# Block states scanned inside the recurrence, paired reciprocals, and batches that multiply by block factors

**Profiler page.** How to read it: one execution, slowest core, us unless ns; L and a number is a source line. 1 busy time by engine, 2 the same in 40 slices (tenths; PEclk the granted TensorE clock), 3 DMA queues, 4 the chain that set the end, 5 groups by cost and what they waited for, 6 DMA issues and landing times. The chain is left out here.

```text
span 1370.0 us, 51284 instructions
## 1 busy us (share of the span) xinstructions
PE 1338.6 (98%) x21228; PEld 899.6 (66%) x21228; DVE 1060.9 (77%) x2716; ACT 797.1 (58%) x2741; POOL 825.6 (60%) x707
## 2 busy tenths in 40 slices
PE   8999999999999999999999999999999999989998
PEld 6556666666666666666666666666666645766776
DVE  5756878787878787878787878787767788999662
ACT  4388475656666666666666666666656634334342
POOL 3155665656556565756565656565646757878673
PEclk9999999999999999999999999999999999999999
DMA  9681141414131413131323222321215354778673
GB/s 371 244 295 37 26 71 26 72 26 72 26 72 26 72 31 67 33 64 35 62 41 57 41 56 41 56 39 27 45 22 101 93 110 121 259 218 287 207 264 123
DMA packets 304297, 134.75 MB, mean 98 GB/s; under 512 B 273073, under 2 KB 275249, under 8 KB 300866
## 3 DMA queue, kind: packets, MB, share of 16 engines
q1 hardware_dynamic: 303600, 131.10, 37.2%
q10 hardware_dynamic: 466, 0.38, 0.1%
HBM read 80.07 MB, written 51.38 MB: 96 GB/s over the span
## 5 line engine op out<-in xcount | busy, mean ns | idle before, releaser
L815 ACT ACTIVATE hs<-pre 128x64 f16<-128x64 f32 x512 | 131.2, 256 | 388.6 <-DVE pre L1611 382.3
L1418 DVE RECIPROCAL gates<-gates 128x64 f32<-128x64 f32 x480 | 244.8, 531 | 0.0
L1625 DVE TENSOR_TENSOR hs<-konst,hs 128x64 f16<-128x64 f32 x512 | 114.7, 224 | 118.5 <-ACT konst L816 118.4
L529 PEld LDWEIGHTS aux<-hs,scanS 128*128 128x128 f16 x4096 | 138.3, 96 | 69.6 <-ACT hs L815 6.5
L529 PEld LDWEIGHTS recb<-hs,scanS 128*128 128x128 f16 x4080 | 137.9, 96 | 69.7 <-ACT hs L815 6.5
L1128 POOL TENSOR_SCALAR hbuf<-hbuf,sup 128x512 f32<-128x512 f32 (+2 forms) x61 | 94.0, 1542 | 131.5 <-ACT hbuf L820 131.5
L529 PE MATMUL aux<-hs,scanS 128*128 128x16 f16 x4096 | 140.4, 169 | 3.9 <-ACT konst L816 1.9
L529 PE MATMUL recb<-hs,scanS 128*128 128x16 f16 x4080 | 139.9, 169 | 1.4 <-ACT hs L815 1.2
L540 PE MATMUL aux<-hs,scanS 128*128 128x32 f16 x4096 | 141.1, 176 | 0.0
L540 PE MATMUL recb<-hs,scanS 128*128 128x32 f16 x4080 | 140.6, 176 | 0.0
L1136 POOL TENSOR_TENSOR gates<-gates 128x512 f32<-128x512 f32 x60 | 76.2, 1269 | 87.9 <-DVE gates L1418 87.9
(11 more groups left out here) (285 smaller groups left out, 3562.8 us busy)
## 6 DMA issues: line engine op xcount, KB each, us to landing
xt<-in_x SPq DMA_DIRECT2D x64, 256.0 KB, 3.9
out<-scanS SPq DMA_DIRECT2D x63, 256.0 KB, 3.0
n_d<-nst SPq DMA_DIRECT2D x60, 256.0 KB, 3.1
x_d<-xt SPq DMA_DIRECT2D x60, 256.0 KB, 4.3
xt<-x_d SPq DMA_DIRECT2D x28, 512.0 KB, 5.7
stage<-in_w SPq DMA_DIRECT2D x11, 1024.0 KB, 7.3
xw<-n_d SPq DMA_DIRECT2D x14, 512.0 KB, 6.0
late<-n_d SPq DMA_DIRECT2D x14, 512.0 KB, 6.3
```

The lines of the kernel that those rows point to most:

```text
L529: nc.tensor.matmul(sums[t % 2][:, m, 0, :], wh_lo[:, k, m * P:(m + 1) * P], hs[:, k, 0, :], start=False, stop=False, skip_group_check=True)
L815: nc.scalar.activation(hs[:, :, 0, :], pre[t % 2][:], ACT.Tanh, scale=unscale).then_inc(s_h, 1)
L1418: nc.vector.reciprocal(piece, piece).then_inc(s_r, n)
L1625: nc.vector.tensor_tensor(hs[:, :, 1, :], hps, hs[:, :, 0, :], ALU.subtract).then_inc(s_hs, 1)
```

**Timings so far.**

| what | us |
|---|---|
| device time, median of 3 runs (lowest, highest) | 1369.32 (1368.58, 1373.5) |
| time of the profiled execution / its span | 1371.97 / 1370.0 |
| busy over the span: TensorE matmuls | 1338.6 (98%) |
| VectorE / ScalarE / GpSimd | 1060.9 / 797.1 / 825.6 |
| stretch 600 to 900 us (recurrence): TensorE / VectorE / ScalarE / GpSimd busy | 300.0 / 240.8 / 192.9 / 181.6 |
| stretch 1180 to 1200 us (batches): TensorE / VectorE / GpSimd busy | 19.4 / 19.0 / 16.4 |
| stretch 1300 to 1320 us (batches): TensorE / VectorE / GpSimd busy | 20.0 / 12.5 / 15.8 |
| recurrence's last step ends, last block's gate matmuls begin | 1103, 1107.7 |

**Computes.**

```python
# layer 2: xw = x @ Wx + b;  h_t = tanh(xw_t + h_{t-1} @ Wh), 512 steps
def layer3(s, h0, W_f, b_f, W_i, b_i, W_h, b_h):            # s: [16, 512, 512]
    forget = sigmoid(einsum('bsd,hd->bsh', s, W_f) + b_f)
    inp    = sigmoid(einsum('bsd,hd->bsh', s, W_i) + b_i)
    gate_sum = forget + inp + EPS
    forget_norm, input_norm = forget / gate_sum, inp / gate_sum
    new_info = input_norm * (einsum('bsd,hd->bsh', s, W_h) + b_h)
    log_ret = log(forget_norm + EPS)
    log_cumprod = cumsum(log_ret, axis=1)
    padded = concatenate([zeros, log_cumprod], axis=1)
    scaling = exp(log_cumprod[:, -1:] - padded[:, :-1])      # product of this and all later forget factors
    hidden = cumsum(scaling * new_info, axis=1)
    return hidden + exp(log_cumprod) * h0[:, None]
# layer 4: x + x @ (base + A_b B_b^T), a rank-8 matrix for each batch, made from cond
```

**Patch.** Within a block the new info is now scanned along time on VectorE, with the forget factors of the step before as multipliers (ScalarE copies them beside each other), inside the recurrence; the new info stays in its PSUM bank for that, and the bank is free after the scan. The last state of each block is carried to the next through GpSimd (`carried`). The suffix product multiplies the scanned states, so that a batch needs one multiplication of each block by its factor for later blocks (`ahead`, in PSUM) where it had a multiplication on GpSimd and a scan over 512 steps. Reciprocals are taken of the product of two halves of a tile (4 pieces of 64 columns for each chunk where there were 8), and GpSimd multiplies by the other half. The tables that place the side work are redone, and three fillers that keep the clock become four.

```diff
-PIECES = 8
-PW = TOK // PIECES
+PIECES = 4
+PAIRED = TOK // 2
+PW = PAIRED // PIECES
...
+DVE_EARLY = {4: [("k", 1, 0)], 5: [("k", 1, 1)], 6: [("k", 2, 0)], 7: [("k", 2, 1)], 8: [("k", 3, 0)], 9: [("k", 3, 1)],
+             10: [("a", 3)], 11: [("zr", 0)], 14: [("e", 0)], 18: [("e", 1)], 22: [("k", 0, 0)], 24: [("e", 2)], 29: [("e", 3)], 31: [("k", 0, 1)]}
+DVE_LATE = {0: [("n", 2)], 1: [("v", 2, 0), ("n", 3)], 2: [("v", 2, 1), ("v", 3, 0)], 3: [("v", 3, 1)], 4: [("p", 1, 0)], 5: [("p", 1, 1)],
+            6: [("p", 2, 0)], 7: [("p", 2, 1)], 8: [("p", 3, 0)], 9: [("p", 3, 1)], 10: [("b", 0)], 11: [("z", 0)], 12: [("x1", 0), ("y", 0)],
+            13: [("s", 0)], 14: [("r", 0, 0), ("r", 0, 1)], 15: [("r", 0, 2), ("r", 0, 3)], 16: [("x1", 1)], 17: [("s", 1), ("b", 1)],
+            18: [("r", 1, 0), ("r", 1, 1)], 19: [("r", 1, 2), ("r", 1, 3)], 20: [("x1", 2), ("n", 0)], 21: [("v", 0, 0)], 22: [("v", 0, 1), ("p", 0, 0)],
+            23: [("s", 2), ("b", 2)], 24: [("r", 2, 0), ("r", 2, 1)], 25: [("r", 2, 2), ("r", 2, 3)], 26: [("x1", 3), ("n", 1)],
+            27: [("v", 1, 0), ("v", 1, 1)], 28: [("s", 3)], 29: [("r", 3, 0), ("r", 3, 1)], 30: [("r", 3, 2), ("r", 3, 3)], 31: [("p", 0, 1)]}
...
-REST_PRODUCT, REST_LATER = rest_at(4), rest_at(9)
+REST_PRODUCT, REST_LATER = rest_at(1), rest_at(9)
...
-            return {"x": s_xw, "f": s_gs, "i": s_is, "c": s_n}[kind]
+        def emptied(kind, n):
+
+            return {"x": s_xw, "f": s_gs, "i": s_is, "c": s_V}[kind], n * (2 if kind == "c" else 1)
+
+        def swept(m, h):
+
+            return 2 * C * (NBLK - 1) + rank(m, h)
...
-                            keep_clock_wide(3)
+                                pe.wait_ge(*emptied("f", C * (j - 1)))
+                            keep_clock_wide(4)
...
             def forget_share(b, m):
                 act.wait_ge(s_fr, C * b + m + 1)
                 if b:
+                    act.wait_ge(s_cr, C * (b - 1) + m + 1)
                     act.wait_ge(s_S, 4 * (C * (b - 1) + m + 1))
                     act.wait_ge(s_P, 2 * (C * (b - 1) + m + 1))
                 else:
                     act.wait_ge(s_zero, 2)
                 nc.scalar.activation(gst[:, m, :, 1:SEG], fbuf[:, m % 2, :].rearrange("p (b t) -> p b t", t=TS), ACT.Copy, bias=EPS2).then_inc(s_g, 1)
+                act.wait_ge(s_g, C * b + m + 1)
+                nc.scalar.copy(rbuf[:, m % 2, :].rearrange("p (b t) -> p b t", t=TS), gst[:, m, :, 0:TS]).then_inc(s_gp, 1)
...
                 act.wait_ge(s_S, 4 * (C * (last - 1) + m + 1))
                 act.wait_ge(s_P, 2 * (C * (last - 1) + m + 1))
                 nc.scalar.activation(gst[:, m, group[h], 1:SEG], flast[m][:, side[h]].rearrange("p (b t) -> p b t", t=TS),
                                      ACT.Copy, bias=EPS2).then_inc(s_g, 1)
+                act.wait_ge(s_in, final(m, h))
+                act.wait_ge(s_g, final(m, h))
+                nc.scalar.copy(rlast[m][:, side[h]].rearrange("p (b t) -> p b t", t=TS), gst[:, m, group[h], 0:TS]).then_inc(s_gp, 1)
...
             def shares(b, m):
                 pool.wait_ge(s_r, PIECES * (C * b + m + 1))
-                nc.gpsimd.tensor_tensor(ibuf[:, m % 2, :], ibuf[:, m % 2, :], rbuf[:, m % 2, :], ALU.mult).then_inc(s_in, 1)
-                nc.gpsimd.tensor_tensor(fbuf[:, m % 2, :], fbuf[:, m % 2, :], rbuf[:, m % 2, :], ALU.mult).then_inc(s_fr, 1)
+                if C * b + m:
+                    pool.wait_ge(s_fr, C * b + m)
+                for e in range(2):
+                    nc.gpsimd.tensor_tensor(shared[:, e * PAIRED:(e + 1) * PAIRED], paired[m % 2],
+                                            rbuf[:, m % 2, (1 - e) * PAIRED:(2 - e) * PAIRED], ALU.mult).then_inc(s_rr, 1)
+                pool.wait_ge(s_rr, 2 * (C * b + m + 1))
+                nc.gpsimd.tensor_tensor(ibuf[:, m % 2, :], ibuf[:, m % 2, :], shared, ALU.mult).then_inc(s_in, 1)
+                nc.gpsimd.tensor_tensor(fbuf[:, m % 2, :], fbuf[:, m % 2, :], shared, ALU.mult).then_inc(s_fr, 1)
+
+            def carry_out(b, m):
+                pool.wait_ge(s_V, 2 * (C * b + m + 1))
+                nc.gpsimd.tensor_tensor(carried[:, m, :], nst[:, m, :].rearrange("p (b t) -> p b t", t=TS)[:, :, TS - 1],
+                                        gst[:, m, :, TS], ALU.mult).then_inc(s_cr, 1)
...
             def suffix_share(b, m):
-                pool.wait_ge(s_n, C * b + m + 1)
+                pool.wait_ge(s_cr, C * b + m + 1)
                 pool.wait_ge(s_S, 4 * (C * b + m + 1))
...
             j = NBLK - 1
             add_h(j, 0)
-            suffix_share(j - 2, 3)
+            add_P(j - 2, 3)
             pool.wait_ge(s_xat, 1)
             nc.gpsimd.tensor_tensor(ident[:], ident[:], ident[:], ALU.add).then_inc(s_id, 1)
             pool.wait_ge(s_xbh, 1)
             nc.gpsimd.tensor_tensor(xbl.bitcast(F32R), xbraw, xbh, ALU.subtract).then_inc(s_xbl, 1)
+            shares(j - 1, 0)
+            suffix_share(j - 2, 3)
             pool.wait_ge(d_base, 16)
             pool.wait_ge(s_id, 3)
             for m in range(C):
                 at = slice(m * P, (m + 1) * P)
                 nc.gpsimd.tensor_tensor(braw[:, m, at], braw[:, m, at], ident[:], ALU.add).then_inc(s_b2, 1)
-            shares(j - 1, 0)
+            shares(j - 1, 1)
             base_low(0)
             add_h(j, 1)
-            shares(j - 1, 1)
+            carry_out(j - 1, 0)
             base_low(1)
+            shares(j - 1, 2)
             base_low(2)
+            carry_out(j - 1, 1)
+            add_h(j, 2)
+            shares(j - 1, 3)
             suffix_share(j - 1, 0)
-            shares(j - 1, 2)
-            add_h(j, 2)
+            base_low(3)
             add_P(j - 1, 0)
-            base_low(3)
-            shares(j - 1, 3)
-            suffix_share(j - 1, 1)
+            carry_out(j - 1, 2)
+            carry_out(j - 1, 3)
             add_h(j, 3, 0, OCT - 2)
             add_h(j, 3, OCT - 2, OCT)
-
-            def times_n(k):
-                b, m = k // C, k % C
-                blocks = NBLK - 1 if b < 2 else NBLK
-                if b < 2:
-                    pool.wait_ge(d_e["n"][b], 32)
-                else:
-                    loaded(pool, "n", k)
-                pool.wait_ge(s_F, rank(m, next(h for h in range(3) if b < group[h].stop)))
-                part = nin[b % 2][:, m, 0:blocks * TS].rearrange("p (q t) -> p q t", t=TS)
-                nc.gpsimd.tensor_tensor(part, part, left[:, m, b, 0:blocks].unsqueeze(2).to_broadcast([P, blocks, TS]), ALU.mult).then_inc(s_u, 1)
...
             def later_share(m, h):
-                pool.wait_ge(s_in, final(m, h))
+                pool.wait_ge(s_V, swept(m, h))
                 pool.wait_ge(s_S, scanned(m, h))
-                share = ilast[m][:, side[h]].rearrange("p (b t) -> p b t", t=TS)
-                nc.gpsimd.tensor_tensor(share, share, sfx[:, m % 2, group[h], 1:SEG], ALU.mult).then_inc(s_vs, 1)
+                info = nst[:, m, side[h]].rearrange("p (b t) -> p b t", t=TS)
+                nc.gpsimd.tensor_tensor(info, info, suffix_of(m, h)[:, :, 1:SEG], ALU.mult).then_inc(s_vs, 1)
 
             def add_half(m, h):
...
+            suffix_share(last - 1, 1)
+            add_P(last - 1, 1)
             suffix_share(last - 1, 2)
-            add_P(last - 1, 1)
             suffix_share(last - 1, 3)
             add_P(last - 1, 2)
             add_P(last - 1, 3)
             forget_product(0, 0)
             forget_product(1, 0)
-            later_share(0, 0)
             add_half(0, 0)
-            later_share(1, 0)
             forget_product(2, 0)
             add_half(1, 0)
-            times_n(0)
-            times_n(1)
-            later_share(2, 0)
+            later_share(0, 0)
             forget_product(3, 0)
             add_half(2, 0)
+            later_share(1, 0)
+            later_share(2, 0)
+            add_half(3, 0)
             x3_low(0)
             later_share(3, 0)
-            times_n(2)
             x3_low(1)
-            add_half(3, 0)
-            times_n(3)
-            times_n(C)
             x3_low(2)
-            times_n(C + 1)
             x3_low(3)
-            times_n(C + 2)
             y_low(0)
-            x3_low(C)
-            times_n(C + 3)
-            x3_low(C + 1)
-            times_n(C + 4)
-            for k in range(C + 5, SLOTS):
-                times_n(k)
-                if (k - 3) % C == 0:
-                    y_low((k - 3) // C - 1)
-                x3_low(k - 3)
+            for k in range(C, SLOTS):
+                x3_low(k)
+                if k % C == C - 1:
+                    y_low(k // C)
                 if k in REST_PRODUCT:
                     forget_product(*REST_PRODUCT[k])
                 if k in REST_LATER:
+                    add_half(*REST_LATER[k])
                     later_share(*REST_LATER[k])
-                    add_half(*REST_LATER[k])
-            for k in range(SLOTS - 3, SLOTS):
-                x3_low(k)
-            y_low(B - 1)
...
```

(138 more changed lines are left out.)

110 lines of the change are left out of this document (50 added, 60 removed), and 5 rows, old and new, of the table DVE_LATE.

**After the run.** Change in run time: +1.6%.

| | us |
|---|---|
| device time of the changed kernel, median of 4 runs (lowest, highest) | 1393.07 (1391.23, 1395.31) |
| kernel before in the same comparison, median | 1370.5 (1368.58, 1373.5) |
| ratio, 95% interval | 1.0163 (1.0138 to 1.0189) |
| profiled execution of the changed kernel / its span | 1392.56 / 1389.7 |

The change made the kernel slower by 1.6%; the two profiled spans differ by 19.7 us. VectorE's subtraction (the third operation of every step) occurs 512 times, so its start times cut both traces into stretches. The sums of the columns are the spans.

What follows compares the result with a forecast made beforehand. TensorE was taken to fill the recurrence's steps, then wait for VectorE and GpSimd in the batches. Terms 1.5 + 3 + 4 - 13 gave about -5 us; leaning a little further, it predicted 1363 us, range 1354 to 1372.

Steps and rivals of the forecast that it cites:

- the term for the recurrence: Recurrence steps: those now holding a carry and two scans come to about 1.7 us, just fitting; +1.5 us for stalls.
- +3 us at the entry to the last block's gates: Recurrence's end: last sweep and carries on GpSimd stand ahead of the last states' addition, which TensorE awaits; +3 us.
- +4 us for the first batch: First batch: comes later, as VectorE has four more suffix scans and four last-block scans ahead of it; +4 us.
- -13 in the batches: Batches: 1.22 us scans become 0.69 us products, so the 7.6 us of waits and two clock dips go; -13 us.
- strongest way to the other side: GpSimd's longer share chain makes VectorE wait inside steps, first batch 6 us late: 1377 us; slower by over 0.5% given 0.12.

**Why the prediction was wrong.**

The prediction was 1363 us in a range of 1354 to 1372, about 5 us faster by its own sum; the kernel took 1393.07 us, 1.0163 times the time before.

The step that failed is the term for the recurrence: 1.5 us for stalls of its steps. It measured 24.0 us, 9.9 in blocks 1 to 14 and 14.1 in the last block. The other terms were nearer: +3 us at the entry to the last block's gates measured 2.7, +4 us for the first batch about 7, and -13 in the batches about -12.

**The main cause is the order of work in queues that run in program order, not the amount of work by itself.** The change made GpSimd's results later: in every block it put the shares of the fourth chunk, four operations where they had been two, ahead of the first chunk's suffix product and of the block's last states, and moved the last suffix scan of that product from step 27 to step 30. Things that have no part in the change stood behind those results. With every operation of the change kept and four placements altered (some loads queued a block earlier, GpSimd's base addition ahead of the shares, one suffix scan a step later, the last carry behind the last states) the kernel took 1377.04 us (ratio 1.0064, 1.0041 to 1.0087); with a fifth, the states of each block ahead of a suffix product, 1372.02 us (1.0038, 1.0017 to 1.0059); and with a sixth, two low parts of the first batch ahead of a share, 1370.15 us (1.0016, 0.9996 to 1.0036): nine tenths of the 1.63 points of slowdown went with order alone (three quarters with the fifth), and what is left, at most 0.36 points by the interval, can't be told from nothing. One reserve: the sixth placement might help the kernel before too, which had the same order there and waited 3.3 us for such low parts; no run tells. The pieces:

1. *A load behind a spill.* SyncE issued the load of the layer-4 factors only after the spill of block 13's first chunk, which moved from 1033 to 1051 us with GpSimd's suffix product (10.1 us later against the steps; the other 7.8 us the recurrence had lost by then). The carry that the product now also waits for was done over 6 us before; the product stood behind the fourth chunk's shares and the later scan. The transposes that need the load stood in TensorE's order in the middle of the last block's steps and waited 6.2 us. With the loads queued one block earlier and nothing else changed, the kernel took 1387.06 us, 6.0 us less. The prediction had no term for it: it followed what the changed results feed, and not what else stands in the queue that waits for them.
2. *A cast behind a matrix addition.* GpSimd's addition to the base matrix was put behind the shares of a chunk; ScalarE waited 3.4 us for it, and the next state with it. With the addition put back ahead the kernel took 1389.58 us, 3.5 us less, of which 1.3 us are the clock that fell behind the wait. Also not in the prediction, though the diff showed the new order of the last block line by line.
3. *The steady blocks.* The prediction put stalls of steps at 1.5 us in all. They were 67.7 us a block instead of 67.1, 9.9 us over fourteen blocks. It counted VectorE's work of a step against its length, which was right for the two scans alone: when GpSimd's addition of the states was put ahead of a suffix product, the step with the scans took 2.1 us again. It failed on what VectorE and ScalarE wait for within a step: 0.89 us for ScalarE's gate in step 28, and two casts on ScalarE, released late by GpSimd, that kept the next state back in step 3. By the trace GpSimd was late there because the fourth chunk's shares now stood ahead of the states (their addition began 3.9 us after the block's first subtraction, and together with it before); no run put these shares back. Moving one suffix scan out of step 28 alone cured that step by 0.4 us and gave 0.2 us back in step 3.
4. *Entry to the last block's gates.* Forecast +3 us, since the last carry on GpSimd stands ahead of the last states' addition: the wait rose from 2.9 to 5.6 us, and fell to 2.9 us again in the kernel in which that carry came after the addition. Right in mechanism and size.
5. *First batch.* Forecast +4 us for VectorE's longer chain, and that term came: VectorE's way from the first low part of the last block to the last sum of the first batch went from 43.3 us (1107.6 to 1150.9) to 47.5 us (1132.0 to 1179.5). TensorE's waits at the first batch rose by more, from 3.3 us between its chunks to 10.2 us ahead of it, and the clock was granted at 0.75 over 1160 to 1180 us. A part of that was order again: GpSimd stood 6.0 us at the share of the third chunk ahead of the first chunk's low part. With two low parts put ahead of that share the wait was 8.1 us in two pieces and the part behind the recurrence 1.4 us shorter. VectorE's longer chain was not shortened in any run, so how much of the remaining wait is its own stays open.
6. *The batches.* Forecast -13 us: right in mechanism, and in size by the estimate below. TensorE's wait for VectorE's sums fell from 7.6 to 0.7 us, and 1200 to 1220 us went from a clock of 0.83 to 1.00. From the last step to the end the kernel with four placements altered took 260.4 us against 265.5 us before, although it waited 10.7 us ahead of its first batch, 7.4 us more than the kernel before waited in it; 5.1 + 7.4 gives some 12.5 us for the batches, an estimate.

The forecast's strongest way to the other side, 1377 us by GpSimd's longer share chain, had the right engine and the wrong link: VectorE never waited for GpSimd's shares in the steps of the changed kernel's trace. The lateness went to TensorE by way of a DMA queue and by way of ScalarE.

The scans and products themselves cost what rows of the kernel before had said: 0.68 us for 256 columns scanned, 0.69 us for a product of 512 columns, against 1.22 us for a scan of 512. The Trainium skill, "DVE: opcode table, instruction layouts, handler registers and perf-mode slots", section "Datapath and trigger behaviour", says that the scan program feeds a result back to an earlier stage and so runs at half throughput; this trace agrees roughly, with 1.22 against 0.69 us for the same 512 columns, 1.8 times as long.

What stays open is the last 0.2%. With six placements altered, the profile has 6.4 us less than before behind the recurrence (the batches' gain, less among other things 4.8 us of longer waits at the first batch), but 1.7 us more in blocks 1 to 14, 2.4 us more in the last block and 1.2 us more before them, so the spans differ by 1.0 us only (1369.0 and 1370.0). But the kernel before runs from 1362.5 to 1374.1 us, and its profiled run is one of the slower ones, so these profiles can't settle a difference of 0.2%.

**What to carry to other kernels.**

When a change makes one engine's result later, list what stands behind the waits for that result in every queue, DMA queues first, and not only what reads the result: here a load with no part in the change was issued 16 us later (8.6 us against the steps) and stopped TensorE for 6.2 us. A reordered list of one engine's work is itself such a change: look at what it puts ahead of work that others wait for. In a kernel whose steps have about half a microsecond of slack, sum the work between two points of the chain for each engine together with the wait ahead of it, step by step; an average busy share (80% for VectorE from 600 to 900 us before, 78% after) and its fall say nothing of that. Taking operations from an engine that bounds nothing gave no time here, while the placing of what replaces them can cost some.

**What the runs showed of the hardware.**

TensorE can pay for a stop a second time, and need not. In the changed kernel it waited 1.98 us for the next state in step 14 of the last block. Behind that its matmuls of 512 columns came every 0.43 us instead of 0.215 for about 2 us:

```profile
1089.32 0.63 PE L597 MATMUL bank<-x2h,wf_l 128*128 128x512 f16 x1
1089.75 0.63 PE L597 MATMUL bank<-x2l,wf_h 128*128 128x512 f16 x1
```

That is the lower of its two levels, 1.2 GHz where 2.4 is full; from 1086 to 1094 us the granted clock was 0.79. Step 15 took 3.37 us for it, 1.3 us more than its neighbours, so a stop of 2.0 us cost 3.4 us. With the base addition put back ahead, which removed the stop, both steps were back at 2.1 us. But in the kernel with one suffix scan moved, TensorE stopped for 1.96 us at the same place, and the clock did not fall (1.00 from 1085 to 1093 us):

```profile
1088.03 0.38 PE L597 MATMUL bank<-x2h,wf_h 128*128 128x512 f16 x1
1088.24 0.38 PE L597 MATMUL bank<-x2h,wf_l 128*128 128x512 f16 x1
```

There step 15 took 2.11 us. So a difference of 1.3 us between two of these profiles can come from the clock alone, and the runs don't show what decides it.

The in-order queues did as the Trainium skill has it in the table of "TensorE: Matmul & The Clock Gate", which calls the queues of ScalarE, VectorE and GpSimd strict first in, first out: in the changed kernel's trace the next state's input was ready for ScalarE at 1085.12 us and was taken up at 1087.77, behind a cast of another layer's matrix for which ScalarE stood idle for 3.4 us.
